# Order of work and height of the mask operands in a fused two-layer attention and experts kernel

**Profiler page.** How to read it: one execution, slowest core, us unless ns; L and a number is a source line. 1 busy time by engine, 2 the same in 40 slices (tenths; PEclk the granted TensorE clock), 3 DMA queues, 4 the chain that set the end, 5 groups by cost and what they waited for, 6 DMA issues and landing times. The chain is left out here.

```text
span 3550.3 us, 66620 instructions
## 1 busy us (share of the span) xinstructions
PE 2813.5 (79%) x21299; PEld 1946.1 (55%) x21313; DVE 2372.7 (67%) x5884; ACT 1521.7 (43%) x2623; POOL 1186.2 (33%) x1336
## 2 busy tenths in 40 slices
PE   0034347777777777499999999999999996999999
PEld 0023224444444444256666666666666655888888
DVE  8978757777767677456666666666666645555555
ACT  3424325444444445245455555445545442222322
POOL 4540221212121121145555555555555550000000
PEclk9987669899998999799999999999999998999999
DMA  1000021322222131101111111111111112010010
GB/s 47 0 6 0 8 40 35 50 35 42 38 44 41 37 48 32 42 18 37 32 35 36 35 35 34 34 34 36 35 34 34 31 29 69 24 35 24 26 33 24
DMA packets 152526, 116.23 MB, mean 33 GB/s; under 512 B 35506, under 2 KB 127155, under 8 KB 152372
## 3 DMA queue, kind: packets, MB, share of 16 engines
q1 hardware_dynamic: 152372, 114.25, 13.8%
HBM read 60.96 MB, written 17.32 MB: 22 GB/s over the span
## 5 line engine op out<-in xcount | busy, mean ns | idle before, releaser
L1498 DVE CUSTOM_DVE_ANT_0 a_scored<-a_pMax,a_causal 128x128 bf16<-128x128 f32 (+3 forms) x1024 | 449.7, 485 | 449.0 <-PE a_pMax L1622 449.0
L846 ACT ACTIVATE a_PT<-a_pST 128x512 f32<-128x512 f32 x640 | 370.6, 597 | 409.6 <-PE a_pST L583 276.4
L907 DVE TENSOR_REDUCE a_max<-a_pMax 128x2 f32<-128x256 f32 (+3 forms) x512 | 406.9, 823 | 202.8 <-PE a_pMax L1043 193.9
L1415 ACT ACTIVATE a_PT<-a_pST 128x1024 f32<-128x1024 f32 (+1 forms) x384 | 338.8, 882 | 363.2 <-PE a_pST L1612 351.8
L1041 PE MATMUL a_pMax<-a_KS,a_QS 96*128 96x128 bf16 (+3 forms) x1024 | 283.2, 328 | 191.1 <-DMA a_QS<-a_mT 122.3
L1364 POOL TENSOR_SCALAR_AFFINE_SELECT a_PT<-a_PT 128x256 f32<-128x256 f32 x512 | 203.0, 409 | 610.7 <-ACT a_PT L1415 580.2
L1901 ACT ACTIVATE m_silu<-m_pG 128x512 f32<-128x512 f32 x256 | 153.3, 599 | 408.9 <-PE m_pG L1993 408.9
L1630 PE MATMUL a_pO<-a_PT,a_V 128*64 128x512 f32 (+3 forms) x2048 | 311.5, 447 | 0.7 <-POOL a_PT L1364 0.7
L1054 PE MATMUL a_pST<-a_QS,a_KS 99*128 99x512 bf16 (+3 forms) x1024 | 256.6, 315 | 16.4 <-ACT a_PT L846 14.4
L1041 PEld LDWEIGHTS a_pMax<-a_KS,a_QS 96*128 96x128 bf16 x1024 | 107.0, 106 | 296.2 <-issue 185.8
L2001 PEld LDWEIGHTS m_pY<-m_w,m_hT 128*128 128x128 f32 x2048 | 248.0, 191 | 9.9
(11 more groups left out here) (281 smaller groups left out, 6798.9 us busy)
## 6 DMA issues: line engine op xcount, KB each, us to landing
a_rden<-inverse_sums_dram SPq DMA_DIRECT2D x256, 128.0 KB, 2.9
a_QS<-a_parts SPq DMA_DIRECT2D x192, 64.0 KB
a_KS<-a_parts SPq DMA_DIRECT2D x192, 64.0 KB
a_xn_staged<-xn SPq DMA_DIRECT2D x32, 256.0 KB, 2.4
a_max_rows<-a_mT SPq DMA_DIRECT2D x512, 2.0 KB
ln_x<-in_L_attn_x SPq DMA_DIRECT2D x8, 512.0 KB, 7.2
a_x<-in_L_attn_x SPq DMA_DIRECT2D x16, 256.0 KB, 2.9
x_dram<-a_att SPq DMA_DIRECT2D x16, 256.0 KB, 3.2
```

What stands on the lines that cost most here:

```text
L846: a.activation(PT[p][:, k], pST[(5 * p + k) % 2][:], ACT.Exp, scale=SCALE).then_inc(exped.sem, 1)
L907: v.tensor_reduce(MX[:, 2 * p:2 * p + 2, j], pMax[j % 2][:, :, 0:(j + 1) * P], AX.X, ALU.max, negate=True).then_inc(maxed.sem, 1)
L1415: a.activation(PT[s.q % 2][:, :, k * TOK:k * TOK + w], pST[:, :, 0:w], ACT.Exp, scale=SCALE).then_inc(exped.sem, 1)
L1498: last = v.tensor_tensor_reduce(scored[:, cc, at:at + w], pMax[:, cc, at:at + w], causal[:, TOK - w:], -1.0, 3e38, ALU.add, ALU.min, MX[pa ...
```

**Timings so far.**

- median of 3 executions: 3543.9 us (3543.62 to 3552.33)
- the profiled execution: 3552.33 us, span 3550.3 us
- PE busy in the span: 2813.5 us (79%)
- DVE busy: 2372.7 us (67%)
- ACT busy: 1521.7 us (43%)
- POOL busy: 1186.2 us (33%)
- 2100 to 2500 us: PE busy, DVE busy, granted clock: 385.23 us, 265.11 us, 1.00

**Task.**

```python
q = jnp.einsum('ntc,hdc->nhtd', x, w_q)
k = jnp.einsum('ntc,hdc->nhtd', x, w_k)
v = jnp.einsum('ntc,hdc->nhtd', x, w_v)
a = jnp.einsum('nhtd,nhsd->nhts', q, k) / jnp.sqrt(jnp.asarray(dk, x.dtype))
...
a = jnp.where(mask[None, None], jnp.asarray(-jnp.inf, a.dtype), a)
a = jax.nn.softmax(a, axis=-1)
y = jnp.einsum('nhts,nhsd->nthd', a, v)
...
return y @ w_o
```

**Modification.** The tiles `max_rows` and `ones_rows` have 64 partitions where they had 128, and the matmul that adds the maxima reads 2 rows for each head (0 to 1 and 32 to 33) where it read 64 (0 to 63 and 64 to 127). On SyncE the copies of the rows go ahead of that of the sums. On ScalarE the second exp and the copy of the turned maxima go ahead of the copies of o and of the sums. On VectorE the multiply of o by the inverse sums goes ahead of the third maxima. On TensorE the weighing is split in two, and its second half and the sums come after the second scores, the second maxima and the turn; the wait for the low part of k leaves the first scores, and the first maxima wait for the low part of the pair two steps on instead of its high part.

```diff
--- before.py
+++ after.py
@@ -1218,8 +1218,8 @@
         XH, XL = sb("xT_high", [P, TOK], F32R), sb("xT_low", [P, TOK], F32R)
         H = [[sb(f"{n}_high{i}", [P, TOK], F32R) for i in range(4)] for n in "qk"]
         L = [[sb(f"{n}_low{i}", [P, TOK], F32R) for i in range(4)] for n in "qk"]
-        MQ = [sb(f"max_rows{i}", [P, TOK], F32R) for i in range(2)]
-        onesr = sb("ones_rows", [P, P], F32R)
+        MQ = [sb(f"max_rows{i}", [64, TOK], F32R) for i in range(2)]
+        onesr = sb("ones_rows", [64, P], F32R)
         V = [sb(f"V{i}", [P, TB, GW]) for i in range(2)]
         PT = [sb(f"PT{i}", [P, 2, 5 * TOK // 2]) for i in range(2)]
         SM = [sb(f"SM{i}", [P, 2, TOK]) for i in range(4)]
@@ -1294,7 +1294,7 @@
                 for h in range(2):
                     for k in range(2):
                         at = (2 * h + k) * TB
-                        sp.dma_start(MQ[i][DH * h + k:DH * h + k + 1, :].bitcast(F32), mT[at:at + TB, :].bitcast(F32)).then_inc(m_put, 16)
+                        sp.dma_start(MQ[i][32 * h + k:32 * h + k + 1, :].bitcast(F32), mT[at:at + TB, :].bitcast(F32)).then_inc(m_put, 16)
 
             def sums_compact(g):
 
@@ -1331,10 +1331,10 @@
                         inverses(s.g - 1)
                     if s.next_x:
                         store_xT(b + 1)
+                    if s.turn_m:
+                        m_rows(s.r + 1, (q + 1) % 2)
                     if s.sums:
                         sums_compact(s.g - 1)
-                    if s.turn_m:
-                        m_rows(s.r + 1, (q + 1) % 2)
                     if s.y_done:
                         store_y(b - 1)
             turns(sp, NB, turn)
@@ -1450,13 +1450,13 @@
                     if s.next_x:
                         x_evac(b + 1)
                     exp(s, 0)
+                    exp(s, 1)
+                    if s.turn_m:
+                        m_evac(s.r + 1)
                     if not s.start:
                         o_evac(s.r - 1, (q - 1) % PB)
                     if s.sums:
                         den_evac(s.g - 1)
-                    exp(s, 1)
-                    if s.turn_m:
-                        m_evac(s.r + 1)
                     if s.project:
                         high(s.r + 3, i3, 0)
                     exp(s, 2)
@@ -1558,13 +1558,13 @@
                         maxima(s.r + 2, q % 2, 1)
                     if s.project:
                         low(s.r + 3, i3, 0)
+                    if s.over:
+                        o_over_sums(s.g - 2, s.at)
                     if s.max:
                         maxima(s.r + 2, q % 2, 2)
                         m_split(s.r + 2, q % 2)
                     if s.project:
                         low(s.r + 3, i3, 1)
-                    if s.over:
-                        o_over_sums(s.g - 2, s.at)
                     if s.out:
                         y_sum(s.g - 2, s.at, s.y_b)
                     if s.next_x:
@@ -1594,8 +1594,6 @@
             def score_round(s, k):
 
                 i, rounds = s.q % 4, ROUNDS[k]
-                if k == 0:
-                    qk_low.wait(pe, 2 * s.r + 1)
                 exped.wait(pe, NS * s.r + k - 1)
                 for at, kb in rounds:
                     keys, queries, w = slice(kb * P, (kb + 1) * P), slice(kb * P, TOK), TOK - kb * P
@@ -1608,7 +1606,7 @@
                 for at, kb in rounds:
                     queries, w = slice(kb * P, TOK), TOK - kb * P
                     for cc in range(2):
-                        rows = slice(DH * cc, DH * cc + DH)
+                        rows = slice(32 * cc, 32 * cc + 2)
                         mm = pe.matmul(pST[:, cc, at:at + w], onesr[rows, :], MQ[s.q % 2][rows, queries], start=False, stop=(at, kb) == rounds[-1])
                 mm.then_inc(st_ready.sem, 1)
 
@@ -1701,7 +1699,7 @@
 
                     def maximum(m):
                         if s.max and m == 0:
-                            qk_high.wait(pe, 2 * (r + 2) + 1)
+                            qk_low.wait(pe, 2 * (r + 2) + 1)
                         if s.max:
                             max_round(r + 2, (q + 2) % 4, m)
 
@@ -1713,10 +1711,7 @@
                     if not s.start:
                         masked.wait(pe, NMASK * (r - 1) + 3)
                         o_in.wait(pe, r - 2)
-                        weigh(before, range(TB))
-                    if s.sums:
-                        v_in.wait(pe, 2 * s.g + 1)
-                        sums(s.g - 1, 2 * ((q // 2 - 1) % 2))
+                        weigh(before, (0, 1))
                     score_round(s, 1)
                     maximum(1)
                     if s.turn_m:
@@ -1727,6 +1722,11 @@
                         else:
                             qk_low.wait(pe, 2 * (r + 2) + 1 if s.max else NR * 2 - 1)
                         turn_m(r + 1)
+                    if not s.start:
+                        weigh(before, (2, 3))
+                    if s.sums:
+                        v_in.wait(pe, 2 * s.g + 1)
+                        sums(s.g - 1, 2 * ((q // 2 - 1) % 2))
                     if s.project:
                         if s.even:
                             if not (first and q < 6):
```

**Outcome.** New time over old: 1.0357, so slower.

The changed kernel took 3671.1 us (3668.24 to 3674.66, 4 runs) beside 3545.07 us of the kernel before: ratio 1.0357, 95% interval 1.0344 to 1.037, so 126 us slower. The profiled execution has a span of 3672.6 us.

The account below looks back on a forecast made before the run. TensorE was taken to bound the second attention. Stalls of 93 and 15 us less 38 us of DMA wait given back made +70 us, so 3614 us, range 3578 to 3652.

Parts of the forecast that it names:

- the one on the mask matmuls: Matmuls adding the maxima on TensorE: columns kept, two still in different rows, so no gain was entered in the sum.
- worse overlap of rows 0 to 1 and 32 to 33: Mask matmuls on TensorE: should these rows overlap less well than array halves, slower still; partly allowed for in 3652 us.
- The low part of k: VectorE's multiply of o delays it: TensorE stalls 1.5 us per pair, 93 us, plus 15 us when turning next x.
- The DMA wait given back: TensorE's 49.2 us wait for rows of maxima: most given back, 0.5 to 0.6 us per pair, some 38 us.
- this wait shrinks only as far as TensorE comes later: Rows of maxima on SyncE follow the inverse sums, so the earlier turn itself doesn't shorten TensorE's 49.2 us wait.
- The other side: Multiply fits a VectorE gap, low part of k in time, 49 us DMA wait gone: about 3497 us; faster 0.10.

**Why the prediction was wrong.**

**Direction right, size wrong.** It said 3614 us (3578 to 3652), +70; measured were 3671.1, +126. The step that failed is the one on the mask matmuls, the matmuls that add the maxima to the scores: their 2-row operands were given neither gain nor cost in the sum, and they cost most of the 126 us.

**The main cause, which the prediction left out of its sum.** The mask matmul with 2-row operands between matmuls of 64 rows opens gaps on TensorE in each of the three rounds of each step: from one start to the next, scores to mask took 0.33 us instead of 0.24, and mask to maxima 0.43 instead of 0.24; with smaller ones behind, 0.79 us a step, 101 us over 128 steps. The weight loads show it too: with operands of 64 rows the load for a matmul starts up to 0.23 us ahead of it, beside the matmul before; with 2 rows the loads for the mask matmul and for the maxima behind it start only with their own matmul. With the operands put back to 64 rows and all else of the change kept, the kernel took 3591.4 us, 80 us less. With the multiply of o put back behind the low part of k as well, the kernel took 3645.0 us with 2 rows and 3531.1 with 64, 114 us apart. In the old order of work the 2 rows alone cost 34 us: there they made the gaps, 0.81 us a step, but also took away the 49 us of wait for the rows of maxima.

The prediction had given these matmuls no gain, since their columns stay, and named worse overlap of rows 0 to 1 and 32 to 33 as a risk to be met by the top of its range. It had the wrong thing in mind: operands of 2 rows at 0 and 64, where the heads' other operands lie, took 3583.7 us, as those at 0 and 32 did (3581.3), and operands of 33 rows took 3554.5. So it is the height that counts, and 33 rows behave almost as 64 do.

The Trainium skill, TensorEngine Tiling (Array Packing), Key Properties and Available Configurations, says that a change of tiling mode drains the engine, and has modes of 64 and of 32 rows; by that rule, if a matmul gets the smallest mode that holds its rows, 2 rows are another mode than 64, and 33 are the same. The traces agree, with 0.43, 0.24 and 0.23 us from mask to maxima with 2, 33 and 64 rows; the mode itself is in no row of them.

**The low part of k: the mechanism was right, its term too large.** The prediction put the multiply of o by the inverse sums, moved ahead of the low part of k, at 2.34 us and so at stalls of 93 + 15 = 108 us. Measured in the changed kernel were 41.7 us. Two things shortened them. The multiply took 1.22 us, as the rows of its line show (count, ns min/median/max); before, then after:

```profile
L1519 DVE TENSOR_TENSOR a_o<-a_o,a_rden x64: 1218/2336/2344, 1562.8 to 2936.7; 128x1024 f32<-128x1024 f32 x64
```

```profile
L1519 DVE TENSOR_TENSOR a_o<-a_o,a_rden x64: 1212/1215/1923, 1563.7 to 3059.0; 128x1024 f32<-128x1024 f32 x64
```

In the step read before, it started at 2208.66 us, right behind a GpSimd add that had started at 2208.63; in the changed kernel it starts first, and the GpSimd instruction behind it is the longer one. It isn't the new place as such: in the two kernels of the new order with the multiply put back, it took 1.22 us too (medians 1216 and 1215 ns), there with most of a GpSimd instruction already done when it started. The timeline of the changed kernel:

```profile
2199.00 1.22 DVE L1519 TENSOR_TENSOR a_o<-a_o,a_rden 128x1024 f32<-128x1024 f32 x1
2199.41 1.07 POOL L1364 TENSOR_SCALAR_AFFINE_SELECT a_PT<-a_PT 128x256 f32<-128x256 f32 x1 [1.08 <-ACT a_PT L1415]
...
2202.01 0.69 DVE L1490 TENSOR_TENSOR a_k_low<-a_pM,a_k_high 128x512 fp32r<-128x512 f32 x1
...
2202.84 0.55 PE L1620 MATMUL a_pMax<-a_k_high,a_q_high 64*128 64x128 f32 x4 [0.28 <-DVE a_k_low L1490]
```

That select takes 0.41 us where the multiply isn't at work. The Trainium skill, GPSIMD Engine Reference, Specifications, has GpSimd's SBUF interfaces shared with VectorE, with contention when VectorE has two SBUF inputs; this multiply has two, and the two engines' times agree with it. The second thing is that the mask gaps hold TensorE back ahead of the same wait: the low part of k ends at 2202.70 and the maxima start at 2202.84, 0.28 us late instead of 1.5. With the new order and operands of 64 rows the same waits came to 69.3 us, and putting the multiply back took 60 us off that kernel: the prediction's mechanism is real, and in the changed kernel it was worth 26 us.

**The DMA wait given back: right, and more, but not by its reason alone.** The prediction gave back 38 of the 49.2 us that TensorE had waited for the rows of maxima. 0.9 us were left. It held that this wait shrinks only as far as TensorE comes later. With operands of 64 rows and the multiply put back, where waits for the low part of k came to 16.9 us only, it was gone as well (2.1 us left). One thing that helped is the short multiply: SyncE sends the rows behind the inverse sums, and VectorE started to invert the sums 2.29 us behind the start of the first maxima on TensorE there and 2.13 us in the changed kernel, instead of 2.81 before (medians of 62 steps).

**Why the parts don't add up.** Measured alone, the 2-row operands are +34 us and the order +44, together 78, and the whole is +126. The wait of 49 us can be given back once only, and either part took nearly all of it away alone (1.4 us left with the 2-row operands alone, 3.2 us with the order alone). That is near the 48 us that are missing, but partly by luck: two more terms don't add up and roughly cancel. The order alone saved 33 us in round 2 of each step, where TensorE had waited briefly for VectorE, and with 2 rows that saving is gone. On the other side the waits for the low part of k were 69.3 us with the order alone and 41.7 in the changed kernel, and with the order alone the clock fell in more batches.

**The split of the weighing wasn't priced.** The weighing of the probabilities with V is done in two halves now. From the turn to the matmul behind it 0.21 us pass instead of 0.03, and the weighing takes 1.65 + 0.80 instead of 2.30: 0.33 us a step, 42 us.

**The sum by the traces.** Mask gaps 101, split weighing 42, waits 43 after (1560 to 3040 us) instead of 57 before (1560 to 2920), -14: +129 us, measured +126. The 101 is what is left after the 33 us that the new order saved in round 2. The terms are medians over steps, the clock that fell in four batches instead of one (about 5 us) isn't among them, and the sum is no more exact than some 10 us. That the split accounts for its 42 us wasn't tried by itself.

**The other side.** The 3497 us named as the strongest way to be faster (3543.9 less 49 is 3495) needed the low part of k in time. With it mostly in time (the multiply put back) and operands of 64 rows the kernel took 3531.1 us, 0.5% faster than before; the new order has a gain in it, which the place of the multiply and the height of the mask operands both hid. It stayed short of 3497 us as the split weighing took 42 us of what the wait and round 2 gave back.

**What to carry to other kernels.**

When a matmul's operand is cut in height, ask whether its neighbours on TensorE have the same height class: here 2 rows between matmuls of 64 cost 0.79 us a step and saved nothing. When two changes each remove the same wait, measure them together too; the wait pays for one of them. An instruction of VectorE has to be priced beside what GpSimd does at that moment, and its duration in a trace may hold a wait (2.34 us against 1.22). A short distance between two matmuls can hold a wait that no list of waits shows (0.15 us a step here): set the end of the other engine's instruction beside the start.

**What the runs showed of the hardware.**

- A switch from 64-row to 2-row matmuls and back added 0.09 us ahead and 0.14 to 0.20 us behind on TensorE at full clock, where TensorE didn't wait for VectorE at the same spot; 33 rows added none behind. With 2 rows the weight loads on both sides of the switch didn't run ahead of their matmuls (0.00 us); with 64 rows they led by up to 0.23 us.
- After 1.97 us without a matmul the granted clock of the next 4.6 us was 0.63, with 0.43 us instead of 0.23 between matmuls of 512 columns; a batch with such a fall took 1.3 us more than one without. The wait's length alone doesn't decide it: behind the same wait the clock stayed up in two batches of twelve; it stayed up behind waits of 1.14 us in every batch with 64 rows, the new order and the multiply put back; and it fell in five of 13 batches with 33 rows in the old order, where the longest wait of TensorE just ahead was 0.6 us.
- The multiply on VectorE and the GpSimd instruction beside it took turns, the one that started later being the longer: the multiply took 2.34 us when a GpSimd add of 1.29 us had started 0.03 us ahead of it, and 1.22 us when it started first, the GpSimd select behind it then taking 1.07 us instead of 0.41.
